# First pass of a spiking MLP block: the weights are loaded in the queue of x, behind two of its tiles

## The chip, the cores and the metric

The kernel runs on one core of a Trainium2 chip. The metric is the device time of one execution in microseconds (us); several executions are timed and their median is given. One further execution is recorded by the profiler, and all durations below come from that one.

## The reference

The input x has the shape (T=4, B=32, C=384, N=196) in float32. The block normalises it over groups of channels, sends it through a batch norm, a spiking neuron (LIF), a product with fc1_w (1536 x 384), a second batch norm and neuron, and a product with fc2_w (384 x 1536), and adds x:

```python
def lif(x_seq):
    def step(v, x):
        v = v + (x - v) / TAU
        s = spike_fn(v - V_TH)
        v = v * (1.0 - s)
        return (v, s)
...
h = batchnorm(x, fc2_gamma, fc2_beta)
h = lif(h)
h = jnp.einsum('tbcn,hc->tbhn', h, fc1_w) + fc1_b[None, None, :, None]
h = batchnorm(h, fc1_gamma, fc1_beta)
h = lif(h)
out = jnp.einsum('tbhn,ch->tbcn', h, fc2_w) + fc2_b[None, None, :, None]
...
x = x + _L0_conv_ref(_gn(x), ...)
```

The group norm (`_gn`, 16 groups over the second axis) takes one mean and variance for each time step and pair of samples, over all channels and positions. The first batch norm needs the statistics of all of x before any neuron can start.

## The kernel before

The 32 samples are cut into G=16 pairs. A **tile** of x is one pair at all four time steps: four transfers of 588 KB each (`load_tile`, L163 to L166), one per time step, each with its own semaphore. SBUF has a ring of XRING=4 such tiles.

The program is written out by hand for each engine, with semaphores between them:

- **First pass.** SyncE (SP) loads the 16 tiles in order (L168 to L171); from tile 4 on it waits until VectorE (DVE) has freed the slot, which is when the statistics of tile g-4 are done (`x_free`). DVE takes the statistics: 12 `bn_stats` per tile (L380), three for each time step, each step behind the wait for its own transfer.
- **Weights.** ScalarE (ACT) issues both weight transfers on its own queue as its first act (L252 for `w1_nat`, L253 for `w2_nat`, 2.36 MB each) and then six small transfers of the per-channel parameters (L255, L257). DVE begins its program with the weights: for each of the two it waits for the transfer and takes for each row the maximum (L364) and the minimum (L365) over the columns, combines them into the largest magnitude (L366), and makes a scale by a power of two out of it (L367 to L371). Only then comes the loop of statistics. ACT scales the weights (L261, L265), TensorE (PE) transposes them (L664, L670), ACT copies the result out of PSUM twice (L276, L277), as f32 and as the f16 high part, and GpSimd (POOL) subtracts to get the f16 low part (L653).
- **After the statistics** DVE, with two small matmuls of PE (L677) and two roots of ACT (L281), turns them into a scale and a bias per channel, pair and time step (L385 to L454). ACT normalises the first tile (L290), DVE runs its neuron (L474, L478) and writes spikes (L486), and the first product begins (L692). PE also waits there for all low parts of the weights.
- **Main part.** The first product runs over 192 jobs (pair, block of 128 hidden channels); the result goes to DRAM (`h_spill`) and comes back for the second neuron and the second product (L709). SP's program for the reloads and stores stands behind its first pass in the same queue.

The weights' landing places `w1_nat` and `w2_nat` lie in memory that the main part uses later; the ring of x and the array of statistics are elsewhere, so that weights and x can land in any order. What the edits touch, word for word:

```python
            for n, (w, sc, rows) in enumerate(((w1_nat, scale1, HC), (w2_nat, scale2, KC))):
                dve.wait_ge(w_loaded[n], 16)
                ...
            for g in range(G):
                r = g % XRING
                for t in range(T):
                    dve.wait_ge(x_loaded[r][t], 16 * (g // XRING + 1))
                    ...
                ins.then_inc(x_free, 1)
```

Of the kernel before, what the change touches and what calls it, by code (L numbers as in the profile page):

```python
# [9 lines left out]
ALU = mybir.AluOpType  # L10
ACT = mybir.ActivationFunctionType
AX = mybir.AxisListType

T, B, C, H, N = 4, 32, 384, 1536, 196
P = 128
# [4 lines left out]
KC = C // P  # L20
HC = H // P
# [6 lines left out]
SPIKE_RING = 3  # L28
STAGES = 4
UNITS = 6  # L30
RESIDS = 3
LAST = G - 2


def pair_of(s):

    return (s + G - XRING) % G
# [6 lines left out]
def spiking_mlp(nc, x, fc1_w, fc1_b, fc1_gamma, fc1_beta, fc2_w, fc2_b, fc2_gamma, fc2_beta, out):  # L44
    with ExitStack() as ctx:
# [15 lines left out]
        scale1 = sb("scale1", [P, 3, HC], F32)  # L61
        scale2 = sb("scale2", [P, 2, KC], F32)
        affine2 = sb("affine2", [P, 2, HC], F32)
        tiny = sb("tiny", [P, 12, HC], F32)
# [5 lines left out]
        x_ring = x_mem[:, :].rearrange("p (r t b k n) -> p r t b k n", r=XRING, t=T, b=PAIR, k=KC)  # L70
        hid = x_mem[:, :].rearrange("p (u m n) -> p u m n", u=UNITS, m=2)

# [21 lines left out]
        lif2_state = sb("lif2_state", [P, 2, 2 * PN], F32)  # L94
        resid = mem[:, SP2:SP2 + RESIDS * KC * TN].rearrange("p (r u k n) -> p r u k n", r=RESIDS, u=T * PAIR, k=KC)
        assert SP2 + RESIDS * KC * TN <= WORDS

        o = over_w1
        w1_nat = mem[:, o:o + HC * C].rearrange("p (m c) -> p m c", m=HC)
        o += HC * C  # L100
        w2_nat = mem[:, o:o + KC * H].rearrange("p (k h) -> p k h", k=KC)
# [17 lines left out]
        w_loaded = [sem("w1_loaded"), sem("w2_loaded")]  # L119
# [23 lines left out]
        affine2_ready = sem("affine2_ready")  # L143
        h_loaded = [sem(f"h_loaded{r}") for r in range(UNITS)]
        h_scaled = sem("h_scaled")
# [5 lines left out]
        final_read = sem("final_read")  # L151
        resid_loaded = [sem(f"resid_loaded{r}") for r in range(RESIDS)]
        resid_biased = sem("resid_biased")
# [7 lines left out]
        @block.sync  # L161
        def _(sp):
            def load_tile(g, r):  # L163
                for t in range(T):
                    sp.dma_start(x_ring[:, r, t, :, :, :].rearrange("p b k n -> p b (k n)"), dram(x, t, g)
                                 ).then_inc(x_loaded[r][t], 16)  # L166

            for g in range(G):  # L168
                if g >= XRING:
                    sp.wait_ge(x_free, g - XRING + 1)  # L170
                load_tile(g, g % XRING)  # L171

            def reload(s):
                if s < G:
                    sp.wait_ge(spikes1_ready, s - XRING + 1)
                    load_tile(pair_of(s), s % XRING)

            def store_hidden(j):
                s, m = JOBS[j]
                sp.wait_ge(g1_read, j + 1)  # L180
                sp.dma_start(h_spill[s, m, :, :], stage[:, j % STAGES, :]).then_inc(h_stored[j % STAGES], 16)

            def load_hidden(u):
                n, q = u // HP, u % HP
                if n >= G:
                    return
                for s, m in ((n, 2 * q), (n, 2 * q + 1)):
                    j = JOB[s, m]
                    sp.wait_ge(h_stored[j % STAGES], 16 * (j // STAGES + 1))
                if u < UNITS:  # L190
                    sp.wait_ge(spikes1_ready, G)
                else:
                    sp.wait_ge(spikes2_ready, u - UNITS + 1)
                sp.dma_start(hid[:, u % UNITS, :, :], h_spill[n, 2 * q:2 * q + 2, :, :].rearrange("m p n -> p m n")
                             ).then_inc(h_loaded[u % UNITS], 16)

            def load_resid(n):
                if n >= G:
                    return
                if n >= RESIDS:  # L200
                    sp.wait_ge(stored[n % RESIDS], 16 * T * (n // RESIDS))
                for t in range(T):
                    sp.dma_start(resid[:, n % RESIDS, t * PAIR:(t + 1) * PAIR, :, :].rearrange("p b k n -> p b (k n)"),
                                 dram(x, t, pair_of(n))).then_inc(resid_loaded[n % RESIDS], 16)

            def store_result(n, t):
                sp.dma_start(dram(out, t, pair_of(n)),
                             resid[:, n % RESIDS, t * PAIR:(t + 1) * PAIR, :, :].rearrange("p b k n -> p b (k n)")
                             ).then_inc(stored[n % RESIDS], 16)

            reload(XRING)
            for s in range(LAST):
                for m in range(HC):
                    store_hidden(JOB[s, m])
                    if m == 8:
                        reload(s + 1 + XRING)
            for q in range(HP):
                for j in range(LAST * HC + 4 * q, LAST * HC + 4 * q + 4):
                    store_hidden(j)
                if q == 0:  # L220
                    for u in range(UNITS):
                        load_hidden(u)
                if q >= 3:
                    load_hidden(UNITS + q - 3)
            load_hidden(UNITS + 3)

            sp.wait_ge(affine2_ready, HP)
            for r in range(STAGES):
                sp.wait_ge(h_stored[r], 16 * len(JOBS) // STAGES)
            load_resid(0)  # L230
            load_hidden(UNITS + 4)
            load_hidden(UNITS + 5)
            load_resid(1)
            load_resid(2)
            for n in range(1, G):
                load_hidden((n + 1) * HP)
                load_hidden((n + 1) * HP + 1)
                sp.wait_ge(g2_read, n * KC)
                for t in range(T):
                    store_result(n - 1, t)  # L240
                for q in range(2, HP):
                    load_hidden((n + 1) * HP + q)
                load_resid(n + 2)
            for t in range(T):
                sp.wait_ge(final_read, t + 1)
                store_result(G - 1, t)
            for r in range(RESIDS):
                sp.wait_ge(stored[r], 16 * T * len(range(r, G, RESIDS)))

        @block.scalar  # L250
        def _(act):
            act.dma_start(w1_nat, fc1_w.rearrange("(m p) c -> p m c", p=P)).then_inc(w_loaded[0], 16)  # L252
            act.dma_start(w2_nat, fc2_w.rearrange("(p k) h -> p k h", k=KC)).then_inc(w_loaded[1], 16)  # L253
            for i, v in enumerate((fc2_b, fc2_gamma, fc2_beta)):
                act.dma_start(par2[:, i, :], v.rearrange("(p k) -> p k", k=KC)).then_inc(par_loaded, 16)  # L255
            for i, v in enumerate((fc1_b, fc1_gamma, fc1_beta)):
# [95 lines left out]
        def _(dve):  # L352
            count = [0]

            def link(ins):
                count[0] += 1
                ins.then_inc(dve_step, 1)
                dve.wait_ge(dve_step, count[0])

            for n, (w, sc, rows) in enumerate(((w1_nat, scale1, HC), (w2_nat, scale2, KC))):  # L360
                dve.wait_ge(w_loaded[n], 16)
                big = tiny[:, 0, 0:rows]
                least = tiny[:, 1, 0:rows]
                link(dve.tensor_reduce(big, w, AX.X, ALU.max))  # L364
                link(dve.tensor_reduce(least, w, AX.X, ALU.min))  # L365
                link(dve.scalar_tensor_tensor(out=big, in0=least, scalar=-1.0, in1=big, op0=ALU.mult, op1=ALU.max))  # L366
                link(dve.tensor_scalar(big, big, 2.0 ** -100, None, ALU.max))  # L367
                expo = tiny[:, 1, 0:rows].bitcast(I32)
                link(dve.tensor_scalar(expo, big.bitcast(I32), 0x7F800000, None, ALU.bitwise_and))
                link(dve.tensor_scalar(sc[:, 0, :].bitcast(I32), expo, -1.0, float(268 << 23), ALU.mult, ALU.add))  # L370
                link(dve.tensor_scalar(sc[:, 1, :].bitcast(I32), expo, float(-(14 << 23)), None, ALU.add))  # L371
                dve.sem_inc(w_scales, 1)
# [5 lines that stand above are left out]
                    for k in range(KC):  # L378
                        e = (g * T + t) * KC + k
                        ins = dve.bn_stats(stats[:, 6 * e:6 * e + 6], x_ring[:, r, t, :, k, :])  # L380
                ins.then_inc(x_free, 1)
            dve.wait_ge(x_free, G)

            st = stats.rearrange("p (s v) -> p v s", v=6)
# [18 lines left out]
            def newton_rsqrt(dst, var, tmp, n):  # L403
# [36 lines left out]
                                     op0=ALU.mult, op1=ALU.mult).then_inc(affine_part, 1)  # L440
# [187 lines left out]
            k, n = KC - 1, G - 1  # L628
            half = (n * KC + k) % 2
            dve.wait_ge(resid_biased, G * KC)  # L630
            for t in range(T):
# [3 lines left out]
                                         scalar=scale2[:, 1, k:k + 1], in1=resid[:, n % RESIDS, at_t, k, :],  # L635
                                         op0=ALU.mult, op1=ALU.add).then_inc(final_read, 1)
# [110 lines left out]
```

## Time and profile before

| what | us |
|---|---|
| median of 3 runs (lowest, highest) | 1769.72 (1769.47, 1770.41) |
| the profiled execution's own time | 1769.78 |
| its span, first to last instruction | 1768.0 |
| PE busy | 1571.1 (89%) |
| DVE busy | 1469.4 (83%) |
| ACT busy | 817.3 (46%) |
| POOL busy | 21.4 (1%) |
| matmuls of the first product, L692 | 777.2 |
| statistics of the first pass, L380 | 89.9 |

The profiled execution lies 0.06 us above the median. Its own time is 1.78 us longer than its span. The page's share of an engine is a mean over the whole program; the profile's slices show PE nearly idle in the first three of 40 (0 to 133 us) except for the transposes of the weights, and full from the fourth or fifth on, so the first pass has to be read by itself, in its own stretches.

### The profile page before, as it was taken

The numbers are of one execution on the slowest core, as the hardware profiler recorded it, in microseconds if no ns is written. First come the engines' busy times: TensorE is split into PE (matmuls) and PEld (weight loads), VectorE is DVE, ScalarE is ACT, GpSimd is POOL, SyncE is SP. The second block draws the span as 40 slices with busy tenths as digits, with TensorE's granted clock in tenths as the row PEclk, the third lists the DMA queues.
The fourth block names the chain that finished last, engine by engine and source line by source line (L and its number), as shares of the span: only waits on it lengthen the run. The fifth ranks groups of instructions, "written<-read, shape, count | busy, mean of one in ns | idle before, by whom it ended". The sixth has DMA issues, their size and how long they took to land.

```text
span 1768.0 us, 22831 instructions
## 1 busy us (share of the span) xinstructions
PE 1571.1 (89%) x9300; PEld 908.1 (51%) x9300; DVE 1469.4 (83%) x2051; ACT 817.3 (46%) x691; POOL 21.4 (1%) x28
## 2 busy tenths in 40 slices
PE   0304999999999999999789799999999999999998
PEld 0202555555555555555445455555555555555555
DVE  5996777777776777779599999999999999999994
ACT  1504555555555555554343645444455445444440
POOL 0400000000000000000000000000000000000000
PEclk9656999999999999999998899999999999999999
DMA  9972666666666666445856877777877877777841
GB/s 325 367 287 107 256 257 250 236 240 241 255 255 255 255 255 255 201 203 203 350 210 237 310 296 286 285 278 293 308 279 283 314 292 291 284 275 297 302 154 55
DMA packets 125929, 459.02 MB, mean 260 GB/s; under 512 B 13568, under 2 KB 15104, under 8 KB 125696
## 3 DMA queue, kind: packets, MB, share of 16 engines
q1 hardware_dynamic: 119040, 452.82, 66.8%
q10 hardware_dynamic: 6784, 4.74, 0.8%
q8 instruction: 73, 1.20, 0.3%
q14 instruction: 32, 0.26, 0.0%
HBM read 264.85 MB, written 192.68 MB: 259 GB/s over the span
## 4 chain that ended last, share of the span: by engine, by line
PE 64%; DVE 30%; issue 3%; DMA 2%; ACT 1%; DVEq 0%; ACTq 0%
PE psum L692 39%; PE psum L709 24%; DVE x_mem L538 7%; DVE lif_state L535 7%; DVE spikes_mem L380 5%; DVE spikes_mem L550 2%; DVE mem L494 2%; DVE mem L550 2%; DVE mem L608 2%; DMA h_spill<-mem 1%; DMA mem<-in_L_conv_fc_w 1%; DVE h_moments L559 1%; DVE tiny L365 1%; DVE tiny L364 1%; ACT x_mem L290 0%
## 5 line engine op out<-in xcount | busy, mean ns | idle before, releaser
L692 PE MATMUL psum<-mem 128*128 128x392 fp8e4 x4608 | 777.2, 330 | 43.1 <-DVE mem L486 22.7
L692 PEld LDWEIGHTS psum<-mem 128*128 128x128 f16 x4608 | 448.2, 97 | 371.8 <-issue 53.6
L494 DVE BATCH_NORM_STATS2 mem<-mem 128x6 f32<-128x392 f32 x768 | 378.3, 555 | 208.8 <-ACT mem L299 208.5
L306 ACT ACTIVATE x_mem<-x_mem,affine 128x1568 f32<-128x1568 f32 x192 | 314.8, 1686 | 371.0 <-DMA x_mem<-h_spill 361.8
L299 ACT ACTIVATE mem<-psum 128x1568 f32<-128x1568 f32 x192 | 283.2, 1476 | 367.5 <-PE psum L692 353.5
L535 DVE SCALAR_TENSOR_TENSOR lif_state<-x_mem 128x784 f32<-128x784 f32 x288 | 267.4, 966 | 1.1 <-DVE affine L575 0.7
L538 DVE SCALAR_TENSOR_TENSOR x_mem<-lif_state,x_mem 128x784 f32<-128x784 f32 x288 | 267.5, 967 | 0.6
L709 PE MATMUL psum<-spikes_mem,w_hi 128*128 128x392 fp8e4 x1152 | 239.6, 330 | 22.4 <-DVE spikes_mem L550 22.4
L709 PE MATMUL psum<-mem,w_hi 128*128 128x392 fp8e4 x1152 | 244.4, 328 | 12.6 <-DVE mem L550 12.6
L709 PE MATMUL psum<-mem,w_lo 128*128 128x392 fp8e4 x1152 | 244.2, 328 | 0.0
L709 PE MATMUL psum<-spikes_mem,w_lo 128*128 128x392 fp8e4 x1152 | 239.1, 329 | 0.0
L709 PEld LDWEIGHTS psum<-spikes_mem,w_hi 128*128 128x128 f16 x1152 | 111.2, 97 | 105.7 <-DVE spikes_mem L550 25.6
L709 PEld LDWEIGHTS psum<-mem,w_hi 128*128 128x128 f16 x1152 | 110.9, 97 | 95.2 <-DVE mem L550 15.7
L709 PEld LDWEIGHTS psum<-spikes_mem,w_lo 128*128 128x128 f16 x1152 | 111.7, 97 | 81.0 <-issue 0.7
L709 PEld LDWEIGHTS psum<-mem,w_lo 128*128 128x128 f16 x1152 | 111.4, 97 | 80.6
L290 ACT ACTIVATE x_mem<-x_mem,affine 128x392 f32<-128x392 f32 x192 | 132.1, 702 | 3.2 <-DVEq L454 3.2
L608 DVE SCALAR_TENSOR_TENSOR mem<-psum,scale,mem 128x1568 f32<-128x1568 f32 x47 | 86.9, 1849 | 44.3 <-PE psum L709 44.3
L380 DVE BATCH_NORM_STATS2 spikes_mem<-x_mem 128x6 f32<-128x392 f32 x192 | 89.9, 552 | 0.1
L550 DVE TENSOR_SCALAR spikes_mem<-x_mem 128x3136 fp8e4<-128x3136 f32 x48 | 83.9, 1784 | 0.1
L550 DVE TENSOR_SCALAR mem<-x_mem 128x3136 fp8e4<-128x3136 f32 x48 | 83.7, 1785 | 0.0
L349 ACT ACTIVATE mem<-mem,par 128x1568 f32<-128x1568 f32 x48 | 75.9, 1587 | 0.0
L474 DVE SCALAR_TENSOR_TENSOR mem<-x_mem 128x588 f32<-128x588 f32 x96 | 69.1, 759 | 1.8 <-ACT x_mem L290 1.8
(83 smaller groups left out, 280.1 us busy)
## 6 DMA issues: line engine op xcount, KB each, us to landing
h_spill<-mem SPq DMA_DIRECT2D x192, 784.0 KB, 3.4
x_mem<-h_spill SPq DMA_DIRECT2D x96, 1568.0 KB, 8.4
x_mem<-in_x SPq DMA_DIRECT2D x112, 588.0 KB, 8.2
mem<-in_x SPq DMA_DIRECT2D x64, 588.0 KB, 11.3
out<-mem SPq DMA_DIRECT2D x64, 588.0 KB, 5.2
mem<-in_L_conv_fc_w ACTq DMA_DIRECT2D x2, 2304.0 KB, 19.9
par<-in_L_conv_fc_b ACTq DMA_DIRECT2D x1, 1.5 KB, 20.4
par<-in_L_conv_fc_gamma ACTq DMA_DIRECT2D x1, 1.5 KB, 20.3
```

Of the source, the lines that this page charges most:

```text
L290: act.activation(x_ring[:, r, t, :, k, :], x_ring[:, r, t, :, k, :], ACT.Identity, scale=affine1[:, g, e:e + 1], bias=affine1[:, g, T * KC ...
L299: act.activation(stage[:, j % STAGES, :].rearrange("p (t n) -> p t n", t=T), halves[:, j % 2, :, :], ACT.Copy).then_inc(g1_read, 1)
L306: act.activation(hid[:, u % UNITS, i, :], hid[:, u % UNITS, i, :], ACT.Identity, scale=affine2[:, 0, m:m + 1], bias=affine2[:, 1, m:m + 1] ...
L349: act.activation(v, v, ACT.Identity, scale=1.0, bias=par2[:, 0, k:k + 1]).then_inc(resid_biased, 1)
L380: ins = dve.bn_stats(stats[:, 6 * e:6 * e + 6], x_ring[:, r, t, :, k, :])
L494: ins = dve.bn_stats(h_stats[:, m, s * T + t, :], stage[:, j % STAGES, t * PN:(t + 1) * PN])
L535: ins = dve.scalar_tensor_tensor(out=state, in0=here, scalar=1.0, in1=here, op0=ALU.is_lt, op1=ALU.mult)
L538: ins = dve.scalar_tensor_tensor(out=after, in0=state, scalar=KEEP, in1=after, op0=ALU.mult, op1=ALU.add)
L550: dve.tensor_scalar(spikes2[n % 2][:, 2 * q:2 * q + 2, :], hid[:, u % UNITS, :, :], 1.0, None, ALU.is_ge, saturate=False).then_inc(spikes2 ...
L608: dve.scalar_tensor_tensor(out=resid[:, n % RESIDS, :, k, :], in0=by_sample[:, e % 2, :, :], scalar=scale2[:, 1, k:k + 1], in1=resid[:, n ...
L692: ins = pe.matmul(halves[:, j % 2, t, :], w[:, k, m * P:(m + 1) * P], spikes1[:, s % SPIKE_RING, k, t * PN:(t + 1) * PN], start=(n == 0), ...
L709: ins = pe.matmul(by_sample[:, e % 2, t * PAIR:(t + 1) * PAIR, :], w[:, m, k * P:(k + 1) * P], spikes2[n % 2][:, m, t * PN:(t + 1) * PN], ...
```

## The change

The two weight transfers leave ACT's queue. SP issues them in its own queue instead: w1 behind tile 1 of x, w2 behind tile 4. DVE starts its program with the statistics of tile 0 and treats w1 behind tile 1 and w2 behind tile 4. The maximum and the minimum with their combination become one reduction over absolute values, so that each weight has five instructions on DVE instead of seven.

```diff
+W_AFTER = (1, 4)
...
                 load_tile(g, g % XRING)
+                if g == W_AFTER[0]:
+                    sp.dma_start(w1_nat, fc1_w.rearrange("(m p) c -> p m c", p=P)).then_inc(w_loaded[0], 16)
+                if g == W_AFTER[1]:
+                    sp.dma_start(w2_nat, fc2_w.rearrange("(p k) h -> p k h", k=KC)).then_inc(w_loaded[1], 16)
...
         def _(act):
-            act.dma_start(w1_nat, fc1_w.rearrange("(m p) c -> p m c", p=P)).then_inc(w_loaded[0], 16)
-            act.dma_start(w2_nat, fc2_w.rearrange("(p k) h -> p k h", k=KC)).then_inc(w_loaded[1], 16)
...
-            for n, (w, sc, rows) in enumerate(((w1_nat, scale1, HC), (w2_nat, scale2, KC))):
+            def weight_scales(n, w, sc, rows):
                 dve.wait_ge(w_loaded[n], 16)
                 big = tiny[:, 0, 0:rows]
-                least = tiny[:, 1, 0:rows]
-                link(dve.tensor_reduce(big, w, AX.X, ALU.max))
-                link(dve.tensor_reduce(least, w, AX.X, ALU.min))
-                link(dve.scalar_tensor_tensor(out=big, in0=least, scalar=-1.0, in1=big, op0=ALU.mult, op1=ALU.max))
+                link(dve.tensor_reduce(big, w, AX.X, ALU.max, apply_absolute_value=True))
...
                 ins.then_inc(x_free, 1)
+                if g == W_AFTER[0]:
+                    weight_scales(0, w1_nat, scale1, HC)
+                if g == W_AFTER[1]:
+                    weight_scales(1, w2_nat, scale2, KC)
```

On DVE, at the start of its program, these are the instructions of before, from the end of w1's scale to the statistics (L380); `mem` holds the weights, `x_mem` the ring of x, `spikes_mem` the statistics:

```order
L369 TENSOR_SCALAR tiny<-tiny 128x12
L370 TENSOR_SCALAR scale<-tiny 128x12
L371 TENSOR_SCALAR scale<-tiny 128x12
L364 TENSOR_REDUCE tiny<-mem 128x3
L365 TENSOR_REDUCE tiny<-mem 128x3
L366 SCALAR_TENSOR_TENSOR tiny<-tiny 128x3
L367 TENSOR_SCALAR tiny<-tiny 128x3
L369 TENSOR_SCALAR tiny<-tiny 128x3
L370 TENSOR_SCALAR scale<-tiny 128x3
L371 TENSOR_SCALAR scale<-tiny 128x3
L380 BN_STATS spikes_mem<-x_mem 128x6 x192
```

The changed kernel's DVE begins so:

```order
L380 BN_STATS spikes_mem<-x_mem 128x6 x24
L366 TENSOR_REDUCE tiny<-mem 128x12
L367 TENSOR_SCALAR tiny<-tiny 128x12
L369 TENSOR_SCALAR tiny<-tiny 128x12
L370 TENSOR_SCALAR scale<-tiny 128x12
L371 TENSOR_SCALAR scale<-tiny 128x12
L380 BN_STATS spikes_mem<-x_mem 128x6 x36
L366 TENSOR_REDUCE tiny<-mem 128x3
```

Two tiles (24 statistics) stand ahead of w1, three more (36) ahead of w2, and the other eleven tiles behind it.

On SP, the queue of the first pass began before with four whole tiles, and then one tile per freed slot:

```order
L165 DMA x_mem<-in_x 128x2x588 x16
L165 DMA x_mem<-in_x 128x2x588 [waits x_free]
L165 DMA x_mem<-in_x 128x2x588 x3
L165 DMA x_mem<-in_x 128x2x588 [waits x_free]
L165 DMA x_mem<-in_x 128x2x588 x3
```

It now has the weights in between:

```order
L166 DMA x_mem<-in_x 128x2x588 x8
L174 DMA mem<-in_L_conv_fc_w 128x12x384
L166 DMA x_mem<-in_x 128x2x588 x8
L166 DMA x_mem<-in_x 128x2x588 [waits x_free]
L166 DMA x_mem<-in_x 128x2x588 x3
L176 DMA mem<-in_L_conv_fc_w 128x4608
L166 DMA x_mem<-in_x 128x2x588 [waits x_free]
```

w1 is issued ahead of tile 2 without a wait. w2 stands behind the first wait for a free slot, the one of tile 4.

## Rows read from the trace of the kernel before

**Rows 1.** The page, chain that ended last: share of the span by line.

```profile
PE psum L692 39%; PE psum L709 24%; DVE x_mem L538 7%; DVE lif_state L535 7%; DVE spikes_mem L380 5%; DVE spikes_mem L550 2%; DVE mem L494 2%; DVE mem L550 2%; DVE mem L608 2%; DMA h_spill<-mem 1%; DMA mem<-in_L_conv_fc_w 1%; DVE h_moments L559 1%; DVE tiny L365 1%; DVE tiny L364 1%; ACT x_mem L290 0%
```

**Rows 2.** The same chain in order of time, 0 to 160 us: start, us, what.

```profile
0.73 16.90 DMA mem<-in_L_conv_fc_w
17.65 4.96 DVE tiny L364
22.64 4.96 DVE tiny L365
27.63 0.18 DVE tiny L366
27.83 0.18 DVE tiny L367
...
28.77 4.96 DVE tiny L364
...
39.87 89.93 DVE spikes_mem L380 x192
129.82 0.51 DVE spikes_mem L385
...
158.62 1.46 PE psum L692 x4
```

**Rows 3.** The page, groups by line: busy, mean ns | idle before, releaser.

```profile
L380 DVE BATCH_NORM_STATS2 spikes_mem<-x_mem 128x6 f32<-128x392 f32 x192 | 89.9, 552 | 0.1
```

**Rows 4.** Stretches of the first pass: length, busy times, PEclk, DMA share, GB/s.

```profile
2.00:18.00 16.00, 0.00 (x0) 0.00 (x0) 0.35 (x1) 0.00 (x0) 0.00 (x0) 1.00 1.05 387
...
25.00:40.00 15.00, 0.88 (x4) 0.72 (x4) 14.33 (x14) 4.44 (x8) 0.00 (x0) 1.00 1.07 358
...
42.00:45.00 3.00, 2.10 (x9) 1.58 (x8) 3.00 (x7) 3.00 (x5) 0.00 (x0) 1.00 0.00 0
...
47.00:120.50 73.50, 14.01 (x56) 8.94 (x56) 73.50 (x158) 20.54 (x44) 20.56 (x21) 0.59 1.03 392
120.50:122.50 2.00, 0.00 (x0) 0.00 (x0) 2.00 (x5) 0.00 (x0) 0.00 (x0) 0.50 0.11 41
```

**Rows 5.** x's transfers (L165), four looks: issue of the last named, us to landing.

```profile
L165 SPq DMA_DIRECT2D x_mem<-in_x x1: 436/436/436, 0.7 to 0.7; - x1
DMA to landing us min/median/max: 4.5/4.5/4.5
L165 SPq DMA_DIRECT2D x_mem<-in_x x1: 1535/1535/1535, 27.2 to 27.2; - x1
DMA to landing us min/median/max: 14.0/14.0/14.0
L165 SPq DMA_DIRECT2D x_mem<-in_x x1: 368/368/368, 45.6 to 45.6; - x1
DMA to landing us min/median/max: 4.1/4.1/4.1
L165 SPq DMA_DIRECT2D x_mem<-in_x x1: 1383/1383/1383, 109.8 to 109.8; - x1
DMA to landing us min/median/max: 13.2/13.2/13.2
```

**Rows 6.** SP's own waits over the whole span: us in total, times, longest.

```profile
SPq L165 <- DVE spikes_mem L380: 54.7, 12, 16.8
```

**Rows 7.** Timeline of ACT and POOL, end of the weights' preparation: start, us.

```profile
42.93 4.49 ACT L265 ACTIVATE mem<-mem,scale 128x1536 f32<-128x1536 f32 x3
...
58.53 10.49 POOL L653 TENSOR_TENSOR w_lo<-mem,w_hi 128x384 f16<-128x384 f32 x12
```

**Rows 8.** Weight transfers of ACT's queue, L252 and then L253: us to landing.

```profile
DMA to landing us min/median/max: 16.9/16.9/16.9
DMA to landing us min/median/max: 22.8/22.8/22.8
```

## The prediction

> **What bounds the kernel now.** I read the chain of work that ended last first. By line [rows 1], 63% of the span is the matmuls of the two products, and what the change touches is small beside them: the statistics 5%, the weight transfer and the two reductions 1% each. The same chain in order of time [rows 2] shows why they are on it at all. For the first 158.62 us there is no product. The chain waits for w1 until 17.65, then DVE works through both weights until 39.87, then through 192 statistics until 129.82; after that come the affine constants, the first neuron, and PE at 158.62. From 129.82 on nothing in the chain is touched by the change, so its whole effect is a shift: **what counts is when the last statistic ends.** The steps behind it (28.8 us up to PE's start, then the main part) are taken as they are.
>
> Inside the first pass two resources take turns. The statistics have no gaps [rows 3]: 89.9 us of work, 0.1 idle, so from 39.87 on DVE is the bound, at 89.93 / 192 = 0.468 us each and 5.62 us per tile of 12. The transfers [rows 4] run at 387 GB/s in the first stretch, at 358 while the tiny parameter transfers are among them, then stand still (0 GB/s from 42 to 45, because the ring of four tiles is full and nothing has been counted), then run at 392. So the transfers lose time while DVE is on the weights, and DVE starts late because it waits for the weights. The landings [rows 5] give the clean figures: the first transfer of x lands at 0.74 + 4.5 = 5.2, the last of tile 3 at 27.2 + 14.0 = 41.2, the first of tile 4 at 45.6 + 4.1 = 49.7, the last of tile 15 at 109.8 + 13.2 = 123.0. That last figure shows one more thing: the bulk stops at 120.5, and 41 GB/s at a share of 0.11, less than two of 16 engines, trickles on to 122.5 [rows 4]. A landing waits for the slowest of the engines: I count by landings, not by GB/s.
>
> **The change part by part.**
>
> *DVE's work.* Each weight loses one reduction and the combining instruction. A weight of the new form costs one reduction with its link (27.63 - 22.64 = 4.99) and four short instructions (28.77 - 27.83 = 0.94) [rows 2], 5.93 us; both 11.9. No row shows a reduction over absolute values. The bounds are the plain reduction of the same 4608 elements (4.96) and twice that, the maximum and the minimum of before; I take 4.96, since the operands and the result are the same. DVE's sum in the first pass is then 89.9 + 11.9 = 101.8, and it can begin when the first transfer lands, at 5.2: not before 107.0.
>
> *The transfers.* They are the same bytes, 16 tiles of 2.41 MB and two weights of 2.36 MB, 43.25 MB. What goes is their pause. The first 14.35 MB (both weights, tiles 0 to 3, and the parameters among them) had all landed by 41.2. The 48 transfers of tiles 4 to 15 landed at a distance of (123.0 - 49.7) / 47 = 1.56 us [rows 5], the pace with the queue kept full. If the queue stays full, the last one lands at 41.2 + 48 x 1.56 = 116.1. That is later than DVE's 107.0, so **the transfers become the bound** and DVE waits for tiles.
>
> Does the queue stay full? Tile g is issued when tile g-4 is counted. DVE is behind a landing by at most some 6 us (a weight's 5.93), and three tiles, 3 x 4 x 1.56 = 18.7 us of transfers, are queued at that time. So SP's waits for a free slot, 12 of them with 54.7 us before [rows 6], remain but starve nothing. w2 stands behind the first of these waits (tile 0 counted, at 5.2 + 3 x 1.56 + 1.4 = 11.3); at that time most of tile 1, w1, tile 2 and tile 3 are still to come.
>
> *The end.* Behind the last landing DVE has three statistics, 1.4 us: 117.5. This needs DVE to be level by then. After w2 it starts tile 5 about 4.4 us late (5.93 less one transfer's 1.56), and recovers 6.24 - 5.62 = 0.62 us per tile: level after about seven of the eleven tiles left.
>
> *The parameters' six small transfers* now head ACT's queue and share the engines with tiles 0 to 3 instead of with the weights; the slow stretch at 358 GB/s is in the 41.2 already, so they count nothing more.
>
> *The weights' preparation* on ACT, PE and POOL is off the path. w2 would land at 5.2 + 19 x 1.56 + 2 x 6.1 (2.36 MB at 387 GB/s), about 47, or 50 with the parameters; its scale is ready by 56. From ACT's scaling of w2 to POOL's last low part it took 58.53 + 10.49 - 42.93 = 26.1 us [rows 7], so it ends near 82. The first who needs ACT or the weights is the first root, after the statistics, at 117.5 and later. With some 35 us of cover it costs nothing; were the cover gone, each late microsecond would be one of the span.
>
> *PE's clock* stands at the lower of its two levels, 1.2 GHz (0.50), in the last stretch [rows 4], after PE idled behind the transposes; it idles there in the changed kernel too, so the first job is taken as it is.
>
> **Sum.** The statistics end at 117.5 instead of 129.8: 12.3 us earlier. From the profiled execution's 1769.78 (0.06 above the median), **1757.5 us**. Unknown costs: the pace of a transfer between 1.53 (588 KB at 392 GB/s, no laggard) and 1.68 (at 358), which is -1.4 to +5.8 us over 48; I take 1.56, measured over the same transfers in the same queue. The reduction between 0 and +4.96 each, of which up to 5.2 would show at the end (below).
>
> **The rivals.**
>
> *1. DVE is late at the end.* If the absolute reduction costs double, w1's block is 10.9: DVE enters tile 2 at 10.9 - 1.6 = 9.3 late, has recovered 1.9 by the end of tile 4 and ends it 7.4 + 1.4 = 8.8 behind its landing; w2, landed 6.1 behind tile 4, is begun 2.7 late, and tile 5 is entered 2.7 + 10.9 - 1.6 = 12.0 late; eleven tiles give back 6.8, and 5.2 stay: 1762.7. A pace nearer 358 GB/s ends at about the same time, 1763. For it: no row prices the new form, and the runs of w1 are only 1536 bytes long, those of x 2352. Against: the stretch with w1 in it ran at 387 [rows 4].
>
> *2. The transfers keep up and DVE is the bound.* Then the pass ends at DVE's 107.0, 22.8 us earlier: 1747.0. Against: 392 GB/s over 73.5 us with the queue never empty [rows 4]; DVE's pace needs 2.41 MB / 5.62 = 428. The Trainium skill ("DMA: Bandwidth & Descriptors", "Measured" and "Where 436 GB/s comes from") has 425 GB/s for 16 MB on one core and a ceiling of 436; by 436 the 43.25 MB would take 99.2 us and this rival would hold. This case's trace does not agree, with 392.
>
> *3. Slower: the weights block x's queue.* In ACT's queue they took 16.9 and 22.8 us to land [rows 8]. If each held its place in a single queue for that long instead of 6.1, tiles 2 and 5 would land 10.8 and another 16.7 later: +27.5, or 1785.0. It decides from 12.3 us of extra holding in all. Against: in that time the engines moved 387 GB/s in total, so the weights were slow because tiles went beside them. For: w1 has six times as many runs of memory as one of x's transfers (128 x 12 against 128 x 2), and no row shows them alone.
>
> *4. No change.* The gain could be swallowed if something else released the affine chain or the product. DVE waits for the weights' low parts ahead of the first neuron, near 135; they would have to come some 50 us later than worked out to be felt, and nothing points there.
>
> **How the numbers follow.** Forecast 79%, rival 1 10%, rival 2 4%, rival 3 3%, rival 4 2%, and 2% for what I have not thought of. The forecast's own spread is the pace (-1.4 upward) and a microsecond or two of DVE's recovery; the range from 1754.5 to 1762.0 takes in this and most of the slow pace, and leaves out the rest of rival 1 and rivals 2 to 4. A measurement of this kernel tells 0.2%, 3.5 us, from no change. Faster by more: forecast, rivals 1 and 2, 0.94. Within: 0.03. Slower: rival 3, 0.03.
>
> **What would show it.** Right: the last statistic ends near 117.5, the statistics have gaps (about 10 us or more in all, released by transfers of x), the transfers run at 385 to 395 GB/s from 2 us to about 114 without a pause, a reduction takes 4.95, and the chain begins with a transfer of x and joins the old one at the first step behind the statistics, with every later step 12 us earlier. Wrong: gapless statistics at the end of the pass (rival 1 or 2, told apart by when they end), a stretch with low GB/s around w1 or w2 (rival 3), or a later step that no longer keeps its old distance from the last statistic.

## The result, and the profile after

The changed kernel takes 1760.13 us (median of 5 runs, 1759.81 to 1760.83) against 1769.67 for the kernel before: a ratio of 0.9947, 95% interval 0.9933 to 0.9962, 9.5 us. The forecast was 1757.5 with a range from 1754.5 to 1762.0. The profiled execution took 1760.13 as well. Its page begins as follows, with the group of the statistics, which answers to [rows 3] (busy, mean ns of one | idle before, and what ended most of it):

```profile
span 1758.3 us, 22827 instructions
...
L380 DVE BATCH_NORM_STATS2 spikes_mem<-x_mem 128x6 f32<-128x392 f32 x192 | 91.6, 551 | 7.8 <-DMA x_mem<-in_x 7.1
```

The statistics had 0.1 us of idle time in front of them before; now it is 7.8 us, 7.1 of it ended by transfers of x. 4.68 of this is the wait for the first transfer, so the gaps between statistics come to some 3 us, less than the "about 10 us or more" that the prediction named as a sign. Most of DVE's idle time stands elsewhere, in front of the two reductions (5.71 and 2.84 us), where it waits for a weight. The timeline of DVE in the first pass (start, us, line, operation, count, idle before and its releaser) shows where:

```profile
4.68 1.50 DVE L380 BATCH_NORM_STATS2 spikes_mem<-x_mem 128x6 f32<-128x392 f32 x3 [4.68 <-DMA x_mem<-in_x]
...
24.39 4.95 DVE L366 TENSOR_REDUCE tiny<-mem 128x12 f32<-128x4608 f32 x1 [5.71 <-DMA mem<-in_L_conv_fc_w]
...
30.31 16.94 DVE L380 BATCH_NORM_STATS2 spikes_mem<-x_mem 128x6 f32<-128x392 f32 x36
50.09 4.95 DVE L366 TENSOR_REDUCE tiny<-mem 128x3 f32<-128x4608 f32 x1 [2.84 <-DMA mem<-in_L_conv_fc_w]
...
56.01 50.62 DVE L380 BATCH_NORM_STATS2 spikes_mem<-x_mem 128x6 f32<-128x392 f32 x108
107.39 12.10 DVE L380 BATCH_NORM_STATS2 spikes_mem<-x_mem 128x6 f32<-128x392 f32 x24 [0.77 <-DMA x_mem<-in_x]
119.52 0.49 DVE L389 TENSOR_TENSOR spikes_mem<-spikes_mem 128x192 f32<-128x192 f32 x1
```

DVE begins at 4.68 instead of 17.65, waits 5.71 and 2.84 us for the two weights, is behind for nine tiles after w2 (108 statistics without a gap), and waits again for tiles near the end: the last 24 take 12.1 us instead of the 11.2 that they take without waits. The pass is over at 119.52, 10.3 us before the 129.82 of [rows 2].

In the chain that ended last, in order of time, a transfer of x now stands close to the end of the pass, where [rows 2] had 89.93 us of statistics in one piece:

```profile
56.01 39.41 DVE spikes_mem L380 x84
95.59 1.43 SPq L166
97.06 13.42 DMA x_mem<-in_x
110.50 4.51 DVE spikes_mem L380 x9
...
148.32 11.75 PE psum L696 x54
```

PE starts at 148.32 instead of 158.62, 10.3 us earlier; the span is 9.7 shorter. The missing 0.6 us is no more than one execution differs from the next: a second profiled execution of the same program (below, changed_again) has a span of 1757.3, 1.0 us shorter, with the last statistic a quarter of a microsecond later.

The stretches of the pass answer to [rows 4] (length, busy times of PE, PEld, DVE, ACT, POOL, PEclk, DMA share, GB/s):

```profile
2.00:26.00 24.00, 0.00 (x0) 0.00 (x0) 13.65 (x25) 1.28 (x1) 0.00 (x0) 1.00 1.04 337
26.00:40.00 14.00, 4.20 (x16) 3.02 (x16) 13.72 (x26) 6.18 (x12) 0.00 (x0) 1.00 1.05 374
40.00:50.00 10.00, 0.00 (x0) 0.00 (x0) 7.25 (x16) 0.00 (x0) 0.00 (x0) 1.00 1.02 413
50.00:115.00 65.00, 11.66 (x56) 7.49 (x56) 63.76 (x128) 24.36 (x46) 20.56 (x21) 0.69 1.04 395
```

The pause is gone, but the first 24 us are slow: 337 GB/s, where before it was 386 over the same stretch. The last transfer of x, against [rows 5], was issued and landed so:

```profile
L166 SPq DMA_DIRECT2D x_mem<-in_x x1: 3971/3971/3971, 103.3 to 103.3; - x1
DMA to landing us min/median/max: 14.6/14.6/14.6
```

It landed at 117.9, not at 123.0, and the last statistic ended 1.6 us behind it.

### The profile page after: what moved, and what is told of

It is laid out like the page before. It is cut to its first block, busy times and chain, and to the rows that moved or that the text cites. A ratio compares the mean times of both kernels' runs of the same rounds, so it can differ in the third digit from the quotient of the medians.

```text
span 1758.3 us, 22827 instructions
## 1 busy us (share of the span) xinstructions
PE 1569.4 (89%) x9300; PEld 906.9 (52%) x9300; DVE 1460.7 (83%) x2047; ACT 817.2 (46%) x691; POOL 21.4 (1%) x28
## 4 chain that ended last, share of the span: by engine, by line
PE 64%; DVE 27%; DMA 3%; issue 3%; SPq 2%; ACT 1%; DVEq 0%; ACTq 0%
PE psum L696 40%; PE psum L713 25%; DVE x_mem L542 7%; DVE lif_state L539 7%; DVE spikes_mem L380 3%; DVE spikes_mem L554 2%; SPq L166 2%; DVE mem L498 2%; DVE mem L554 2%; DVE mem L612 2%; DMA h_spill<-mem 1%; DMA mem<-in_L_conv_fc_w 1%; DVE h_moments L563 1%; DMA x_mem<-in_x 1%; ACT x_mem L293 0%
## 5 line engine op out<-in xcount | busy, mean ns | idle before, releaser
L696 PE MATMUL psum<-mem 128*128 128x392 fp8e4 x4608 | 777.4, 330 | 44.0 <-DVE mem L490 22.6
L696 PEld LDWEIGHTS psum<-mem 128*128 128x128 f16 x4608 | 448.4, 97 | 372.8 <-issue 54.7
L380 DVE BATCH_NORM_STATS2 spikes_mem<-x_mem 128x6 f32<-128x392 f32 x192 | 91.6, 551 | 7.8 <-DMA x_mem<-in_x 7.1
```

The costliest lines, as they stand in the source:

```text
L696: ins = pe.matmul(halves[:, j % 2, t, :], w[:, k, m * P:(m + 1) * P], spikes1[:, s % SPIKE_RING, k, t * PN:(t + 1) * PN], start=(n == 0), ...
```

## The experiments

Theory: after the change the transfers bound the pass, with DVE close behind them. Rivals: DVE still bounds it; or the new queue and the order are what counts. The runs came in three groups, each beside runs of the kernel before on the same chip; its median was 1770.41, 1770.43 and 1769.83, so I give ratios.

**reduce_only.** The kernel before with one edit of the three:

```diff
-                link(dve.tensor_reduce(big, w, AX.X, ALU.max))
-                link(dve.tensor_reduce(least, w, AX.X, ALU.min))
-                link(dve.scalar_tensor_tensor(out=big, in0=least, scalar=-1.0, in1=big, op0=ALU.mult, op1=ALU.max))
+                link(dve.tensor_reduce(big, w, AX.X, ALU.max, apply_absolute_value=True))
```

> The kernel before with only the two reductions and their combination made one; queues and order as before. My theory: DVE is free at 17.65 + 5.93 = 23.6, waits for w2 (lands near 24), is through at about 30.0 and runs 89.9 us of statistics without a gap, to 119.9; the transfers then need no pause and end near 116 to 117.5, so they don't hold it. That is 9.9 us earlier than before, 1759.9 us: practically the whole gain of the full change. Rival: the gain comes from beginning with x and from the queue; then this kernel saves less than 5 us (over 1764.8), with DVE waiting for transfers of x late in the pass.

1760.74 us, ratio 0.9944 (0.9931 to 0.9956). Timeline of DVE:

```profile
17.70 4.95 DVE L363 TENSOR_REDUCE tiny<-mem 128x12 f32<-128x4608 f32 x1 [17.70 <-DMA mem<-in_L_conv_fc_w]
24.18 4.95 DVE L363 TENSOR_REDUCE tiny<-mem 128x3 f32<-128x4608 f32 x1 [0.69 <-DMA mem<-in_L_conv_fc_w]
30.09 89.91 DVE L377 BATCH_NORM_STATS2 spikes_mem<-x_mem 128x6 f32<-128x392 f32 x192
120.03 0.49 DVE L382 TENSOR_TENSOR spikes_mem<-spikes_mem 128x192 f32<-128x192 f32 x1
```

The statistics begin at 30.09, run without a gap and end at 120.0, half a microsecond after those of the full change. One reduction per weight, in the old order and the old queues, gives the whole gain: the two ratios, 0.9944 and 0.9947, can't be told apart.

**order_only.** The changed kernel with the two reductions back (the diff above, reversed, in the changed kernel).

> The changed kernel with the maximum, the minimum and their combination back (two reductions per weight). My theory: each weight costs DVE 11.1 instead of 5.9; w1 is treated from 24.4 to 35.5, tiles 2 to 4 end at 52.4, w2 at 63.5, and 132 statistics without a gap end at 125.3, which is 5.8 us later than in the changed kernel: 1765.9 us, with DVE and no longer the transfers as the bound. Rival (transfers bound the pass whatever DVE does): within 1.5 us of the changed kernel's 1760.1.

1766.22 us, ratio 0.9976 (0.9966 to 0.9986). Timeline of DVE:

```profile
63.45 61.84 DVE L383 BATCH_NORM_STATS2 spikes_mem<-x_mem 128x6 f32<-128x392 f32 x132
125.33 0.50 DVE L392 TENSOR_TENSOR spikes_mem<-spikes_mem 128x192 f32<-128x192 f32 x1
```

The last statistic ends at 125.3, as worked out, behind 132 statistics without a gap. Order and queue without the reduction give 4.2 us, the reduction alone 9.7, and both together 9.5 (10.5 in the second set of runs of the changed kernel, changed_again below). The parts don't add: each shortens DVE's side, and near 119 the transfers hold the end (half_stats below).

**act_queue.** The changed order on DVE, but the weights' transfers back in ACT's queue:

```diff
-                if g == W_AFTER[0]:
-                    sp.dma_start(w1_nat, ...)
-                if g == W_AFTER[1]:
-                    sp.dma_start(w2_nat, ...)
...
+            act.dma_start(w1_nat, ...)
+            act.dma_start(w2_nat, ...)
             for i, v in enumerate((fc2_b, fc2_gamma, fc2_beta)):
```

> The changed kernel with the two weight transfers back at the head of ACT's queue, order on DVE as changed. My theory: the same bytes go through the same engines, so the pass ends within 1 us of the changed kernel's 119.5 (1759 to 1761 us); tiles 0 and 1 land later (tile 1 near 27 us instead of 18), w1 and w2 earlier. If the 1.8 us by which the last landing came later than forecast (117.9 against 116.1) are the price of the small parameter transfers beside a single queue, the last landing goes back to about 116. Rival: the queue is what counts, and the pass ends 3 us or more later or earlier.

1760.32 us, ratio 0.9943 (0.9927 to 0.9958). Timeline of DVE, and the last transfer of x:

```profile
28.87 4.93 DVE L364 TENSOR_REDUCE tiny<-mem 128x12 f32<-128x4608 f32 x1
...
57.53 61.85 DVE L378 BATCH_NORM_STATS2 spikes_mem<-x_mem 128x6 f32<-128x392 f32 x132
119.42 0.49 DVE L387 TENSOR_TENSOR spikes_mem<-spikes_mem 128x192 f32<-128x192 f32 x1
```

```profile
L166 SPq DMA_DIRECT2D x_mem<-in_x x1: 1377/1377/1377, 103.7 to 103.7; - x1
DMA to landing us min/median/max: 13.2/13.2/13.2
```

The same end, though for another reason: here DVE is the last (132 statistics without a gap), since tile 1 ends only at 28.9. The last landing, 116.9, went back one of the 1.8 us. So the queues of the change cost the transfers 1.0 us, and 0.8 is still open. The edit also puts the parameters behind the weights again, in ACT's queue, so it doesn't tell a single queue from parameters at the head of the other one.

**half_stats.** Half of each statistic's positions; this kernel leaves out part of the computation:

```diff
-                        ins = dve.bn_stats(stats[:, 6 * e:6 * e + 6], x_ring[:, r, t, :, k, :])
+                        ins = dve.bn_stats(stats[:, 6 * e:6 * e + 6], x_ring[:, r, t, :, k, 0:N // 2])
```

> The changed kernel with statistics over only the first 98 of 196 positions of each sample, so half the work of each of the 192 instructions; this part of the computation is left out. My theory (transfers bound the pass): the last landing stays at 117.9 within 0.5, and the pass ends 0.8 behind it, near 118.7, 0.8 earlier than the changed kernel's 119.5, although DVE has some 45 us less to do. Rival (DVE bounds): the pass ends 5 us or more earlier.

1759.44 us in one run. Timeline of DVE at the end of the pass:

```profile
116.31 0.89 DVE L380 BATCH_NORM_STATS2 spikes_mem<-x_mem 128x6 f32<-128x196 f32 x3 [0.58 <-DMA x_mem<-in_x]
117.80 0.89 DVE L380 BATCH_NORM_STATS2 spikes_mem<-x_mem 128x6 f32<-128x196 f32 x3 [0.60 <-DMA x_mem<-in_x]
118.73 0.49 DVE L389 TENSOR_TENSOR spikes_mem<-spikes_mem 128x192 f32<-128x192 f32 x1
```

Every group of three waits for its transfer, one each 1.5 us, and the pass ends at 118.73: 0.8 earlier, though a group of three takes DVE 0.89 us instead of 1.50. The last transfer lands at 103.1 + 14.6 = 117.7, against 117.9. In the changed kernel the transfers are the bound; this is shown.

**changed_again, par1_late, long_runs, w2_behind_10** ran as one group. changed_again is the changed kernel once more, the control of the other three.

> The changed kernel itself, as a control beside the next three on the same chip. Every theory: 1760.1 us within 0.7, last landing of x near 117.9, last statistic ends near 119.5.

1759.96 us, ratio 0.9943 (0.9928 to 0.9958); last landing 103.6 + 14.6 = 118.2, last statistic at 119.77.

par1_late moves three of the six parameter transfers behind x:

```diff
-            for i, v in enumerate((fc1_b, fc1_gamma, fc1_beta)):
-                act.dma_start(par1[:, i, :], v.rearrange("(m p) -> p m", p=P)).then_inc(par_loaded, 16)
...
+            for i, v in enumerate((fc1_b, fc1_gamma, fc1_beta)):
+                sp.dma_start(par1[:, i, :], v.rearrange("(m p) -> p m", p=P)).then_inc(par1_loaded, 16)
```

> The changed kernel with the three parameter transfers of the first product (1536 runs of 4 bytes each) taken from ACT's queue and issued by SP behind tile 15; they are needed only in the second batch norm, some 700 us later. My theory: the low rate of the changed kernel between 2 and 26 us (337 GB/s against 387 before) is mostly their price, because they now run beside the only queue that carries large transfers; without them w1 lands 1.5 to 2 us earlier (near 22.5 instead of 24.4), the last landing comes near 116.2 and the last statistic ends near 117.8: 1758.4 us, 1.7 below the control. Rival (the single queue itself, or w1's short runs, is slow): the rate between 2 and 26 us stays under 350 GB/s and the time within 0.7 us of the control.

1757.29 us, ratio 0.9926 (0.9912 to 0.9939), 2.7 below the control; the intervals overlap, but the slowest of its four runs (1757.84) is faster than the control's fastest (1759.05). Stretches, and then the timeline of DVE:

```profile
2.00:26.00 24.00, 0.00 (x0) 0.00 (x0) 14.91 (x25) 1.28 (x1) 0.00 (x0) 1.00 1.02 369
26.00:40.00 14.00, 4.20 (x16) 3.02 (x16) 13.72 (x29) 6.18 (x12) 0.00 (x0) 1.00 1.05 400
```

```profile
23.12 4.95 DVE L367 TENSOR_REDUCE tiny<-mem 128x12 f32<-128x4608 f32 x1 [4.81 <-DMA mem<-in_L_conv_fc_w]
...
117.47 0.50 DVE L390 TENSOR_TENSOR spikes_mem<-spikes_mem 128x192 f32<-128x192 f32 x1
```

The rate of the first 24 us rises from 337 to 369 GB/s, and the pass ends at 117.47, 2.3 before the control's. Without these 18 KB the forecast's 117.5 is met, but partly by chance: the 41.2 us that it starts from hold some 1.3 us of the parameters' slow stretch (an estimate: 15 us at 358 instead of 392 GB/s), which this kernel doesn't have, and its first 24 us, at 369 GB/s instead of the 386 of before, lose some 1.0 us of that again. w1 came 1.4 us earlier than in the control (24.55), a little less than expected.

long_runs changes which partition holds which hidden channel, so that each partition's share of w1 lies in one run:

```diff
-                    sp.dma_start(w1_nat, fc1_w.rearrange("(m p) c -> p m c", p=P)).then_inc(w_loaded[0], 16)
+                    sp.dma_start(w1_nat, fc1_w.rearrange("(p m) c -> p m c", p=P)).then_inc(w_loaded[0], 16)
...
-                act.dma_start(par1[:, i, :], v.rearrange("(m p) -> p m", p=P)).then_inc(par_loaded, 16)
+                act.dma_start(par1[:, i, :], v.rearrange("(p m) -> p m", p=P)).then_inc(par_loaded, 16)
...
-                        ins = pe.transpose(psum[:, q % 4, k * P:(k + 1) * P], w2_nat[:, k, m * P:(m + 1) * P],
+                        ins = pe.transpose(psum[:, q % 4, k * P:(k + 1) * P], w2_nat[:, k, m:H:HC],
```

> The changed kernel with the hidden channels dealt to partitions in the other order (channel p*12+m instead of m*128+p), so that w1 arrives in runs of 18432 bytes instead of 1536 and the parameters in runs of 48 bytes instead of 4; the transposes of w2 then read every twelfth column. My theory: it takes the gain of par1_late without moving anything and w1's own 0.5 us (334 GB/s with w1 against 357 with x): last statistic near 117.3, 1757.9 us, 2.2 below the control. Rival (DVE bounds the pass): DVE has no gap behind w2 and the time stays within 0.7 us of the control.

1756.66 us, ratio 0.9922 (0.9910 to 0.9934), 3.3 below the control. Timeline of DVE:

```profile
22.25 4.95 DVE L366 TENSOR_REDUCE tiny<-mem 128x12 f32<-128x4608 f32 x1 [4.01 <-DMA mem<-in_L_conv_fc_w]
...
104.33 12.09 DVE L380 BATCH_NORM_STATS2 spikes_mem<-x_mem 128x6 f32<-128x392 f32 x24 [0.75 <-DMA x_mem<-in_x]
116.46 0.49 DVE L389 TENSOR_TENSOR spikes_mem<-spikes_mem 128x192 f32<-128x192 f32 x1
```

The pass ends at 116.46, 0.8 earlier than expected, and still with waits for x. w1 lands another 0.9 us earlier than in par1_late. In both, tile 1 has landed at 16.7; from there w1 takes 6.4 us in par1_late and 5.5 here, so the short runs of w1 cost about 0.9 us.

w2_behind_10 has `W_AFTER = (1, 10)` instead of `(1, 4)`.

> The changed kernel with w2 behind tile 10 instead of tile 4. My theory: the last landing of x stays near 117.9 (same bytes), but DVE enters tile 11 some 4.4 us late, near 93.4, and five tiles give back only 0.62 us each; 60 statistics without a gap end at 121.5, 2.0 later than in the control: 1762.1 us. Rival (place in the queue doesn't matter as long as the bytes are the same): within 0.7 us of the control.

1761.22 us, ratio 0.9949 (0.9936 to 0.9963), 1.3 above the control. Timeline of DVE:

```profile
92.87 28.17 DVE L380 BATCH_NORM_STATS2 spikes_mem<-x_mem 128x6 f32<-128x392 f32 x60
121.08 0.49 DVE L389 TENSOR_TENSOR spikes_mem<-spikes_mem 128x192 f32<-128x192 f32 x1
```

DVE never becomes level behind a w2 that comes so late, and the pass ends at 121.08, 1.3 after the control's 119.77 (2.0 were expected, from 121.5). The trace shows the place and the mechanism; the medians, 1.3 us apart with overlapping intervals, only agree with it.

**reduce_long and act_long** put the dealing of long_runs into reduce_only and act_queue, to ask whether order and queue matter once the transfers are quicker.

> reduce_only (order and queues of before, one reduction per weight) with the dealing of hidden channels of long_runs. My theory: DVE bounds this order, whatever the transfers do: it is free of the weights near 30 (w2 lands near 24 as before) and 192 statistics without a gap end at 119.5 to 120, so 1760.5 us, within 0.7 of reduce_only, while long_runs reached 1756.7. Then the order of the change is worth some 3.5 us once the transfers are quicker, though it showed nothing on top of the single reduction. Rival (the longer runs are what gains, in any order): 1757.5 or less.

1756.14 us, ratio 0.9923 (0.9909 to 0.9938). My theory fell here. Timeline of DVE:

```profile
10.43 4.95 DVE L363 TENSOR_REDUCE tiny<-mem 128x12 f32<-128x4608 f32 x1 [10.43 <-DMA mem<-in_L_conv_fc_w]
16.69 4.95 DVE L363 TENSOR_REDUCE tiny<-mem 128x3 f32<-128x4608 f32 x1 [0.48 <-DMA mem<-in_L_conv_fc_w]
...
22.60 80.37 DVE L377 BATCH_NORM_STATS2 spikes_mem<-x_mem 128x6 f32<-128x392 f32 x168
103.83 12.10 DVE L377 BATCH_NORM_STATS2 spikes_mem<-x_mem 128x6 f32<-128x392 f32 x24 [0.86 <-DMA x_mem<-in_x]
115.97 0.49 DVE L382 TENSOR_TENSOR spikes_mem<-spikes_mem 128x192 f32<-128x192 f32 x1
```

I had let w2 land near 24 as before. With runs of 18432 bytes, w1 is there at 10.4 instead of 17.7 and w2 by 16.7: beside the queue of x the weights now get the larger share. The statistics begin at 22.6, and the transfers bound the pass again, at 115.97.

> act_queue (the changed order on DVE, weights at the head of ACT's queue) with the dealing of hidden channels of long_runs. My theory: in act_queue DVE had waited 16.9 us for tiles 0 and 1, which landed late beside the weights, and was through with w2 at 57.5; 132 statistics without a gap follow it. Long runs change little of that (w1 was there in time), so the pass ends near 119, DVE bound: 1759.7 us, 3 above long_runs; here the queue counts. Rival (the queue doesn't matter): within 0.7 of long_runs's 1756.7.

1760.89 us, ratio 0.9948 (0.9931 to 0.9964). Timeline of DVE:

```profile
14.42 1.50 DVE L378 BATCH_NORM_STATS2 spikes_mem<-x_mem 128x6 f32<-128x392 f32 x3 [14.42 <-DMA x_mem<-in_x]
...
59.03 61.84 DVE L378 BATCH_NORM_STATS2 spikes_mem<-x_mem 128x6 f32<-128x392 f32 x132
120.91 0.49 DVE L387 TENSOR_TENSOR spikes_mem<-spikes_mem 128x192 f32<-128x192 f32 x1
```

The same thing from the other side: the weights take the share that tile 0 needs, its first transfer lands at 14.4 instead of 5.3, and a DVE that wants x first starts late. It takes 4.75 us more than reduce_long, which ran in the same group and loads in the same queues and the same layout but has DVE begin with the weights (and 4.2 more than long_runs): what is loaded first has to be what is used first.

## Why the prediction was right, and where it was 2 us short

- **DVE stops being the bound and the transfers take over: right.** half_stats shows it for the changed kernel.
- **A weight's block on DVE, 5.93 us: right.** From 24.39 to 30.31 it is 5.92; the reduction over absolute values takes 4.95, so the doubled price of rival 1 doesn't occur.
- **The queue stays full: right.** No stretch after 2 us without transfers. SP's waits for a free slot, which the prediction let stand, fell from 54.7 us to 3.3. DVE was level after nine tiles, not seven: the transfers ran at 395 GB/s behind w2, 6.1 us per tile instead of 6.24, so a tile gave back 0.48 us instead of 0.62. It was still in time.
- **The weights' preparation stays off the path, POOL done near 82: right.** POOL's work in the trace runs 2.06 us into the stretch from 80 to 90, and the step behind the statistics waits for none of it.
- **The last landing at 116.1: 1.8 us too early.** The step that failed is "the parameters' six small transfers ... count nothing more". I took the 41.2 us of the kernel before as if it held their whole price. It held only a part: before, the rest of their 4-byte runs went through at the start of the pause of [rows 4], where it cost nothing, and the change removes the pause. The queues of the kernel before from 40 to 42 us show it (packets, MB, share of the 16 engines; q1 is SP's queue, q10 ACT's, and a run of memory counts as one packet):

```profile
q10 hardware_dynamic: 2388, 0.01, 67.5%
q1 hardware_dynamic: 33, 0.04, 6.1%
```

That is half of the 4608 runs, and the last two of these transfers landed at 41.7 and 42.0, behind the 41.2 that I took to include them. In reduce_only, without the pause, they landed at 46.4 and 56.0, beside x. There and in act_queue, where the queues are those of before, the last landing is 116.9: 0.8 us behind the forecast. The other 1.0 us appears with the queues of the change: from 2 to 10 us they carry 315 GB/s where act_queue has 363, and w1's short runs go through beside the parameters, 7.2 us from tile 1's landing to w1's. par1_late prices the three parameter transfers at 2.3 us of the pass, long_runs the short runs of the parameters and of w1 at 3.3. Even there the stretch from 2 to 10 has only 327 GB/s. Why it starts more slowly isn't settled: in every run with a single queue for x and the weights, the three smaller transfers of the second product's parameters run in the same time at the head of ACT's queue, and no run separates the two.
- **12.3 us forecast, 10.3 measured at the end of the pass** and 9.5 in the medians. Rivals 2 and 3 didn't happen: 395 GB/s is too little for DVE to be the bound, and w1 landed 19.2 us after its issue, 12.0 of which are the eight transfers of x queued ahead of it. A mild form of rival 3's sign is there: 330 GB/s from 18 to 24, around w1. par1_late has 382 in that stretch, so most of this is the parameters and not w1. The 337 GB/s of the first 24 us also lie under the 358 that the prediction took for the slowest pace; the range held because this pace didn't last: from 50 to 115 us it is 395.
- What the prediction did not ask is how much of the gain each edit brings. It treated the order as the means by which the transfers lose their pause; reduce_only shows that the shorter reduction alone frees the ring early enough.

Three versions beat both kernels: reduce_long (1756.14), long_runs (1756.66) and par1_late (1757.29), with overlapping intervals. The first needs neither the new order nor the new queue.

## What to carry to other kernels

When a resource will become the bound, add up its whole traffic, the tiny transfers too, and look where they run today: work that hides in a pause comes out when the pause goes. Where two edits shorten the same side of a race, run each alone; here the simplest, one reduction instead of two, had it all. Of two queues that shared the engines here, the one with the longer runs got more, so the layout of a load decides what arrives first.

## What the runs showed of the hardware

- Three transfers of 1536 runs of 4 bytes, 18 KB in all, lowered the rate beside them from 369 to 337 GB/s over 24 us: 0.77 MB, some 2.0 us at 392 GB/s (an estimate from these figures), and from 400 to 374 over the next 14.
- Two queues side by side don't share by bytes. From 2 to 10 us, reduce_only (w1 in runs of 1536 bytes) and then reduce_long (18432) moved in the queues of x (q1, runs of 2352 bytes) and of the weights (q10):

```profile
q1 hardware_dynamic: 734, 1.65, 57.7%
q10 hardware_dynamic: 818, 1.26, 42.9%
...
q10 hardware_dynamic: 158, 2.65, 80.9%
q1 hardware_dynamic: 178, 0.42, 17.1%
```

The packets are nearly equal in number, the bytes are not. The same 2.36 MB of w1 landed at 17.7 in runs of 1536 bytes and at 10.4 in runs of 18432, beside the same transfers of x, whose first one went from 5.3 to 14.4 (act_queue and act_long). The Trainium skill ("DMA: Bandwidth & Descriptors", "Queues, rings and completion order") says that an engine takes turns between queues packet by packet. The packet counts and the two times agree with turns that are not weighed by size.
- The last transfer's landing waited for a small remainder: in the changed kernel 24 GB/s, a sixteenth of the full rate and 0.06 of the 16 engines, as much as one engine, still run from 117.0 to 117.5, two microseconds after the bulk:

```profile
115.00:115.50 0.50, 0.00 (x0) 0.00 (x0) 0.49 (x2) 0.00 (x0) 0.00 (x0) 0.50 0.46 165
...
117.00:117.50 0.50, 0.00 (x0) 0.00 (x0) 0.50 (x3) 0.00 (x0) 0.00 (x0) 0.50 0.06 24
```

- The reduction over absolute values of 128 x 4608 f32 elements takes 4.95 us, what the plain maximum took.
